# Work moved between engines around a second norm, a joint of two attention turns, and two expert routers

## The chip, the cores and the metric

The kernel runs on one core of a Trainium2 chip. The metric is the device time in microseconds of one execution, from the first to the last instruction and what lies around them; for the kernel before it is the median of three runs. The engines named below are PE (TensorE, with its weight loads as PEld), DVE (VectorE), ACT (ScalarE), POOL (GpSimd) and SP (SyncE, which only issues DMAs). Each runs its own list of instructions in the order in which it is written, and waits for others by semaphores.

## The reference, cut to what matters

The reference is a network of two layers, each an attention block and an expert block, every block with a modulated layer norm ahead and a gated residual behind it. Tokens: 4 batches of 512, of 128 numbers each.

```python
x = L0_attn_x
h = _layernorm(x) * (1 + ca) + sa
x = x + ga * _L0_attn_ref(h, ...)        # softmax attention with relative positions
h = _layernorm(x) * (1 + cb) + sb
x = x + gb * _L0_ffn_ref(h, ...)         # 14 experts, one for each token
h = _layernorm(x) * (1 + ca) + sa        # the "second norm" of this text
x = x + ga * _L1_attn_ref(h, ...)        # causal attention by features
h = _layernorm(x) * (1 + cb) + sb
x = x + gb * _L1_ffn_ref(h, ...)         # 8 experts, one for each token

# _L1_attn_ref, 16 heads of 8
q = (elu(q) + 1 + 1e-4) / sqrt(8);  k = elu(k) + 1 + 1e-4
num = einsum(q, cumsum(k * v));  den = einsum(q, cumsum(k)) + 1e-4
out = num / den                          # then Wout and a norm with gamma and beta

# both expert blocks: the router
assignments = argmax(x @ router_w)       # one expert for each of the 2048 tokens
```

## The kernel before, in words

The four batches are kept as 16 tiles of 128 tokens. PSUM has eight banks of 512 numbers a partition, called `W[0]` to `W[7]`; which bank a result goes to decides what it must wait for.

**The routers** (`router` on DVE, `route` on PE, run once per layer). PE makes the logits, DVE a one-hot row `r_one` of 16 columns for each token, in 16 tiles. To sort the tokens by expert, each token's rank in its expert is needed. PE makes two products with the one-hots of all tiles at once, 256 columns each: with a strict triangle (L1428), the tokens of the same expert ahead in the same tile, and with ones (L1429), the count of each expert in each tile. DVE copies the counts to SBUF (L844) and adds them up over the tiles in four doubling steps (`running`, L807), in a buffer `sums` whose first half POOL has cleared. The last of the running counts is each expert's total, from which DVE derives how many tiles of 128 rows it takes, where they begin, each token's position, and the list of tokens by tile. The list releases POOL's gathers; the tiles' experts release SP's weight loads.

**The second norm** (`combine`, `batch_norm` and `keep_values` on DVE). As each batch's expert results arrive, DVE scales and adds them, takes mean and variance, waits for ACT's square root (L1196), normalizes (L899), and then adds the bias to the values of the batch before (L907). PE turns a batch's four tiles into its own bank (L1242, `turn4`), ACT modulates it (L1198) into `h_all`, PE makes its values (L1511) into a bank of its own.

**The attention by features** runs in two turns of two batches (`HALVES`), each with eight steps of one tile (`STEPS`). At a turn's start come four projections of 512 columns, q and k of two batches (`QK`), into `W[0]` to `W[3]` (L1536). For each, ACT takes a Relu (`below`, L1205) and an Exp of it (L1207), and DVE a maximum (L996) and an addition (L999 or L1001). DVE also clears the running state (L990). PE turns each batch's k features (L1242) for ACT to keep; POOL lays out q by heads (L536). A step is then: weights on PE (L1529), masks on DVE (L1019) and POOL, the state's part (L1554) and the masked part (L1565), the state's update (L1571), a copy on ACT, a turn back, and on DVE the division by `den` (`normalize`, L1008 to L1012). The first turn's projections are issued when all four batches are normalized; the second turn's during the last step of the first, and ahead of the second turn's features DVE makes the last division of the first turn.

The lists `PE1`, `DVE1`, `ACT1` and `POOL1` at the top write each engine's order in this stage down; `nth` gives from them the semaphore count that an item stands for, so a list must say what the engine's code does.

Of the kernel before, what the change touches and what calls it, by code (L numbers as in the profile page):

```python
# [34 lines left out]
P = 128  # L35
# [74 lines left out]
for _k in HALVES:  # L110
    PE1 += [(_k, e) for e in ("turn0", "turn1", "a0")]
    DVE1 += [(_k, f"{e}{w}") for w in QK for e in ("max", "fin")]
    for _s in STEPS:
        PE1 += [(_k, f"out{_s}")] + ([(_k, f"sum{_s}")] if _s // 2 < CT - 1 else [])
        PE1 += [(_k, f"a{_s + 1}")] if _s + 1 in STEPS else ahead(_k, QK)
        PE1 += [(_k, f"t{_s}")]
        DVE1 += [(_k, f"m{n}_{_s}") for n in range(3)] + ([(_k, f"{e}{_s - 1}") for e in ("den", "rden", "at")] if _s else [])
        DVE1 += [(_k, f"state{_s}")] if _s // 2 < CT - 1 else []
    DVE1 += ahead(_k, ["zero"]) + [(_k, f"{e}{STEPS[-1]}") for e in ("den", "rden", "at")]
ACT1 = in_turn(lambda k: [f"{e}{w}" for w in QK for e in ("below", "exp")] + ["ktok0", "ktok1"] + [e for s in STEPS for e in (f"raw{s}", f"out{s}")])  # L120
# [20 lines left out]
def adaln_kernel(nc: bass.Bass, t: dict, out: bass.AP):  # L141
    with ExitStack() as ctx:
# [116 lines left out]
        sums = in_k4(0, 1024).rearrange("p (u c e) -> p u c e", u=2, e=EP)  # L259
# [204 lines left out]
        def _(pool):  # L464
# [23 lines left out]
            pool.memset(sums, 0.0)  # L488
# [62 lines left out]
        def _(dve):  # L551
# [260 lines left out]
            def router(n, E):  # L812
# [28 lines left out]
                def by_tile(i):  # L841
                    return sums[:, i].rearrange("p c e -> p (c e)")

                link(dve.tensor_copy(by_tile(0)[:, NT * EP:2 * NT * EP], W[1][:, 0:NT * EP]))  # L844
                s = running(by_tile, NT, EP)
                total = sums[:, s, 2 * NT - 1, :]

# [11 lines left out]
                                       sums[:, s, NT - 1:2 * NT - 1, :], ALU.add))  # L859
                link(dve.tensor_tensor(r_a[:, :, :], r_a[:, :, :], bc(n_tiles[:, :].unsqueeze(1), every), ALU.add))  # L860
# [42 lines left out]
            def keep_values(c):  # L903

                dve.wait_ge(v_proj, c + 1)
                for i in range(CT):
                    ins = dve.tensor_tensor(v_one[:, CT * c + i, :, 0:DK], W[4 + c][:, P * i:P * i + P].rearrange("p (h d) -> p h d", h=H),  # L907
                                            brow[:, 1, :].rearrange("p (h d) -> p h d", h=H), ALU.add)
                if c == B - 1:
                    ins.then_inc(v_done, 1)  # L910
# [65 lines left out]
            keep_values(B - 1)  # L976
            for k in HALVES:
# [14 lines left out]
                if k == 0:  # L992
                    half_begins(0)
                for i, w in enumerate(QK):
                    dve.wait_ge(a1, nth(ACT1, f"exp{w}", k))
# [7 lines left out]
                def normalize(s):  # L1003

                    u, c = s % 2, s // 2
                    pe(f"t{s}")
                    heads = W[4 + 2 * u].rearrange("p (h f) -> p h f", h=H)
                    done(dve.tensor_scalar(den[:, u, :], heads[:, :, DK], FEAT_EPS, None, ALU.add))  # L1008
                    at_step(f"den{s}")
                    done(dve.reciprocal(rden[:, u, :], den[:, u, :]))  # L1010
                    at_step(f"rden{s}")
                    done(dve.tensor_tensor(x_norm[:, cut(2 * CT * k + CT * u + c), :].rearrange("p c (h d) -> p (c h) d", h=H), heads[:, :, 0:DK],  # L1012
                                           bc(rden[:, u, :].unsqueeze(2), [P, H, DK]), ALU.mult))

                for s in STEPS:
# [5 lines left out]
                    if s:  # L1021
                        normalize(s - 1)
# [6 lines left out]
                normalize(STEPS[-1])  # L1029
# [18 lines left out]
        def _(act):  # L1048
# [143 lines left out]

            for c in range(B):
                four = slice(CT * c, CT * c + CT)
                act.wait_ge(b_mv, c + 1)
                act.activation(std[:, four], mean_var[:, four, 1], ACT.Sqrt, bias=eps).then_inc(b_std, 1)  # L1196
                act.wait_ge(ln_turn, 2 * B + c + 1)
                act.activation(h_all[:, c, :], W[c], ACT.Identity, scale=modx[:, 1, 1, c:c + 1], bias=modx[:, 1, 0, c:c + 1]).then_inc(ln_h, 1)  # L1198
            for k in HALVES:
# [3 lines left out]
                for i, w in enumerate(QK):  # L1203
                    act.wait_ge(p1, nth(PE1, w, k))
                    done(act.activation(feat[:, i, :], W[i], ACT.Relu, scale=-1.0, bias=bqk_less[:, i % 2:i % 2 + 1]))  # L1205
                    act.wait_ge(a1, nth(ACT1, f"below{w}", k))
                    done(act.activation(feat[:, i, :], feat[:, i, :], ACT.Exp, scale=-1.0))  # L1207
# [30 lines left out]
        def _(pe):  # L1238
# [175 lines left out]
            def route(n, E):  # L1414
# [90 lines left out]

            for c in range(B):
                pe.wait_ge(ln_norm, c + 1)
                turn4(W[c], lambda i: x_norm[:, CT * c + i, :], ln_turn)
                pe.wait_ge(ln_h, 2 * B + c + 1)
                for i in range(CT):  # L1510
                    ins = pe.matmul(W[4 + c][:, P * i:P * i + P], h_all[:, c, P * i:P * i + P], wT[:, 6, :], start=True, stop=True)  # L1511
                ins.then_inc(v_proj, 1)
            for k in HALVES:
# [19 lines left out]
                def projections(k):  # L1533

                    for i in range(len(QK)):
# [134 lines left out]
```

## Time and profile before

| | us |
|---|---|
| median of three runs (874.19, 874.33, 877.31) | 874.33 |
| the profiled execution | 871.41 |
| its span, first to last instruction | 869.6 |
| PE busy | 717.1 (82%) |
| DVE busy | 536.9 (62%) |
| ACT busy | 405.0 (47%) |
| POOL busy | 281.1 (32%) |
| mean granted TensorE clock, 1 is full speed | 0.906 |

The shares are means over stages that differ. The first attention ends at about 504 us; the first router is at 520 to 550, its experts up to 613, the second norm's batches at 608 to 634, the first turn at 634 to 682 and the second at 682 to 724, the second router at 753 to 779 and its experts up to the end. The changed lines run between 530 and 780.

How to read the rows further below: a time is in us from the span's start. In the chain of waits a row is start, length, and what the end of the execution hung on in that stretch; an entry such as "DVE k L844" is an engine, the tile it writes and its line. In the timeline a row gives start, busy length, engine, line, operation, what it writes from what, shapes and count, and in brackets how long the engine stood idle before it and who released it.

### The profile page before, as it was taken

To read this page: it belongs to the slowest core of one execution; us is meant where nothing else is said; L and a number is where in the kernel's file an instruction comes from. 1 tells how busy PE (TensorE), PEld (TensorE's weight loads), DVE (VectorE), ACT (ScalarE), POOL (GpSimd) and SP (SyncE) were. 2 spreads that over 40 slices of the span, in tenths; PEclk is the share of its full clock that TensorE was granted. 3 is DMA by queue.
4 is the path that set the end of the run, shared out by engine and by line. 5 is a ranking of instruction groups with operands and counts; after the bars stand their busy time and mean duration, and the time that the engine had idled before them with its cause. 6 is when DMAs were issued, how large, how long until landed. Compare 5 with 4: busy or idle time off the path is not lost.

```text
span 869.6 us, 21893 instructions
## 1 busy us (share of the span) xinstructions
PE 717.1 (82%) x8869; PEld 509.9 (59%) x8869; DVE 536.9 (62%) x1267; ACT 405.0 (47%) x961; POOL 281.1 (32%) x260
## 2 busy tenths in 40 slices
PE   3879999999999999999999954493489796518992
PEld 2356667666666666666666624473346464508992
DVE  5646766767667666666766577431846567763554
ACT  3736666665566556665566432142142423103441
POOL 0133333333334323333343000572525250015641
PEclk9989999999999999999999985698579898657996
DMA  8400004010030100303000031484100003118753
GB/s 315 106 10 2 2 3 99 3 25 2 2 96 5 26 3 2 81 19 93 2 2 3 12 142 49 111 192 64 37 1 2 1 2 122 49 27 279 238 147 109
DMA packets 35585, 53.99 MB, mean 62 GB/s; under 512 B 8304, under 2 KB 26736, under 8 KB 35104
## 3 DMA queue, kind: packets, MB, share of 16 engines
q1 hardware_dynamic: 27824, 43.99, 16.5%
q0 software_dynamic: 2912, 5.97, 3.5%
q10 hardware_dynamic: 4752, 2.64, 1.0%
q8 instruction: 72, 1.18, 0.6%
q14 instruction: 25, 0.20, 0.1%
HBM read 36.60 MB, written 7.60 MB: 51 GB/s over the span
## 4 chain that ended last, share of the span: by engine, by line
PE 69%; DVE 15%; DMA 5%; POOL 4%; issue 3%; ACT 2%; SPq 1%; DVEq 0%; ACTq 0%; POOLq 0%
PE banks L1242 16%; PE banks L1301 13%; PE banks L1308 8%; PE banks L1356 6%; PE banks L1337 6%; POOL rel_v L500 3%; PE banks L1456 3%; PE banks L1453 2%; PE banks L1466 2%; PE banks L1529 2%; PE banks L1565 2%; PE banks L1554 2%; PE banks L1275 2%; DMA rel_v<-tokens,tok_of 2%; DMA q<-q 1%
## 5 line engine op out<-in xcount | busy, mean ns | idle before, releaser
L681 DVE TENSOR_REDUCE neg_max<-banks 128x1 f32<-128x512 f32 x256 | 175.6, 686 | 150.5 <-PE banks L1308 150.2
L1103 ACT ACTIVATE probs<-banks,neg_max 128x512 f32<-128x512 f32 x256 | 176.0, 687 | 167.2 <-DVE neg_max L681 167.2
L478 POOL TENSOR_TENSOR qst<-q,cst_h 128x512 f16<-128x512 f16 x64 | 66.5, 1039 | 282.2 <-PE banks L1308 278.3
L1242 PE MATMUL banks<-cst,probs 128*128 128x128 f32 x1024 | 137.2, 273 | 4.7 <-DVE ring L676 3.3
L1301 PE MATMUL banks<-rel_k,q2st 128*128 128x512 f16 x512 | 133.6, 384 | 8.5 <-POOL q2st L482 8.5
L1242 PEld LDWEIGHTS banks<-cst,probs 128*128 128x128 f32 x1024 | 119.4, 141 | 34.2 <-issue 7.8
L482 POOL TENSOR_TENSOR q2st<-q,cst_h 128x512 f16<-128x512 f16 x64 | 87.7, 1371 | 18.9 <-DMA q<-q 18.9
L500 POOL DMA_INDIRECT rel_v<-tokens,tok_of x52 | 49.7, 956 | 136.0 <-DVE tok_of L882 62.3
L676 DVE COPY ring<-banks 128x512 f32<-128x512 f32 x128 | 87.1, 681 | 1.9 <-PE banks L1242 1.8
L1110 ACT COPY ring<-banks 128x512 f32<-128x512 f32 x128 | 74.1, 579 | 12.8 <-PE banks L1242 12.8
L1301 PEld LDWEIGHTS banks<-rel_k,q2st 128*128 128x128 f16 x512 | 39.7, 98 | 66.8 <-issue 35.9
L1308 PE MATMUL banks<-k,qst 128*32 128x512 f16 x1024 | 78.8, 384 | 0.0
L1337 PE MATMUL banks<-ring,rel_v 128*16 128x128 f32 x2048 | 78.1, 273 | 0.3 <-DVE ring L676 0.3
L1337 PEld LDWEIGHTS banks<-ring,rel_v 128*16 128x16 f32 x2048 | 54.4, 97 | 28.7 <-issue 0.9
L1356 PE MATMUL banks<-ring,v_all 128*32 128x128 f32 x2048 | 67.4, 273 | 0.2 <-issue 0.2
L1242 PE MATMUL banks<-cst,x_norm 128*128 128x128 f32 x96 | 23.9, 407 | 49.1 <-DVE x_norm L899 19.3
L1356 PEld LDWEIGHTS banks<-ring,v_all 128*32 128x32 f32 x2048 | 56.8, 110 | 0.9 <-issue 0.8
L1103 ACT ACTIVATION_READ_ACCUMULATOR probs<-banks,neg_max 128x1 f32 x256 | 49.6, 194 | 0.0
L1242 PEld LDWEIGHTS banks<-cst,x_norm 128*128 128x128 f32 x96 | 17.0, 214 | 54.0 <-DVE x_norm L899 20.4
L1456 PE MATMUL banks<-k,ring 128*128 128x128 f32 x300 | 45.1, 288 | 0.3 <-DVE k L938 0.2
L944 DVE SCALAR_TENSOR_TENSOR q<-banks,ring,q 128x128 f32<-128x128 f32 x92 | 25.9, 345 | 31.2 <-ACT q L1160 31.2
L1160 ACT ACTIVATE q<-banks,ring 128x128 f32<-128x128 f32 x92 | 26.2, 368 | 34.3 <-PE banks L1456 34.3
(205 smaller groups left out, 985.3 us busy)
## 6 DMA issues: line engine op xcount, KB each, us to landing
ring<-in_experts_dram SPq DMA_DIRECT2D x23, 516.0 KB, 4.5
q<-q SPq DMA_DIRECT2D x32, 256.0 KB
ring<-in_experts_dram SPq DMA_DIRECT2D x29, 129.0 KB, 3.4
rel_v<-in_rel_v_dram SPq DMA_DIRECT2D x1, 3584.0 KB, 16.3
tokens<-x_norm SPq DMA_DIRECT2D x8, 256.0 KB, 2.3
rel_v<-in_w_dram SPq DMA_DIRECT2D x1, 2048.0 KB, 7.9
results_by_expert<-k ACTq DMA_DIRECT2D x29, 64.0 KB, 3.4
ring<-in_w_dram SPq DMA_DIRECT2D x1, 1792.0 KB, 7.2
```

The lines of the kernel that those rows point to most:

```text
L482: pool.tensor_tensor(q2st[:, u], q2[:, lb % 2, :, :, lanes].rearrange("p h x l -> p x l h"), bc(m_query.unsqueeze(1).unsqueeze(3), shape), ...
L500: pool.indirect_dma_start(out=x_row[n][:, j, :], out_offset=None, in_=x_rows, in_offset=bass.IndirectOffsetOnAxis(ap=tok_of[:, j:j + 1], a ...
L676: dve.tensor_copy(p_t[:, slot_of(group_at(s)), :, b, :], W[2 + k % 2].rearrange("p (c m) -> p c m", c=CT)).then_inc(kept_dve, 1)
L681: dve.tensor_reduce(neg_max[:, n % 4:n % 4 + 1], scores_bank(n), AX.X, ALU.max, negate=True).then_inc(max_ready, 1)
L1103: act.activation(probs[:, n % 4, :], scores_bank(n), ACT.Exp, bias=neg_max[:, n % 4:n % 4 + 1], accum_out=row_sum[:, b, g:g + 1]).then_inc ...
L1110: act.copy(p_t[:, slot_of(group_at(s)), :, b, :], W[2 + k % 2].rearrange("p (c m) -> p c m", c=CT)).then_inc(kept_act, 1)
L1242: ins = pe.transpose(dst[:, P * c:P * c + P], src(c), ident[:, :])
L1301: pe.matmul(scores_bank(n), q2st[:, u, HQ * b:HQ * b + HQ].rearrange("p q l h -> p (q l h)"), rel_k[:, half, XW - L - QG * g:XW - QG * g], ...
L1308: ins = pe.matmul(scores_bank(n)[32 * q:32 * q + 32, :], qst[:, s % 2, HQ * b + q].rearrange("p l h -> p (l h)"), k4[:, b, q, :], start=Fa ...
L1337: ins = pe.matmul(W[7][32 * pair:32 * pair + 2 * DK, P * (g % UG):P * (g % UG) + P], rel_v[:, y:y + 2, :].rearrange("p y d -> p (y d)"), c ...
L1356: ins = pe.matmul(W[4][32 * q:32 * q + 32, P * b:P * b + P], v_all[:, CT * b + c, 32 * q:32 * q + 32], p_t[:, lo:lo + UG, c, b, 32 * q:32 ...
L1456: ins = pe.matmul(W[2 * (j % 2)][:, P * f:P * f + P], w1[:, u, P * f:P * f + P], xT[:, j % 2, :], start=True, stop=True)
```

## The change

Three things, in one edit.

Routers: the counts are no longer a product of their own with a doubling sum on DVE. PE accumulates, tile by tile, the ones-product of tile c's one-hot row into all columns of the tiles behind it, in the bank where the strict product already stands; so that bank holds the rank over all tiles, and 16 further columns the totals. DVE reads both there.

Second norm: values go to two banks in alternation, the norm's transposes to two others, so `W[0]` to `W[3]` are free early. PE issues the first turn's four projections behind batch 1's values. ACT takes the four Relus behind batch 2's modulation and the four Exps behind batch 3's square root, ahead of batch 3's modulation. DVE adds batch 3's value bias ahead of the fourth feature.

Joint of the turns: DVE makes the second turn's first two features before the first turn's last division.

```diff
-    DVE1 += [(_k, f"{e}{w}") for w in QK for e in ("max", "fin")]
+    DVE1 += [(_k, f"{e}{w}") for w in QK[:2] for e in ("max", "fin")]
+    DVE1 += [(_k - 1, f"{e}{STEPS[-1]}") for e in ("den", "rden", "at")] if _k else []
+    DVE1 += [(_k, f"{e}{w}") for w in QK[2:] for e in ("max", "fin")]
...
-ACT1 = in_turn(lambda k: [f"{e}{w}" for w in QK for e in ("below", "exp")] + ["ktok0", "ktok1"] + ...)
+ACT1 = in_turn(lambda k: ([f"{e}{w}" for w in QK for e in ("below", "exp")] if k else [f"{e}{w}" for e in ("below", "exp") for w in QK]) + ["ktok0", "ktok1"] + ...)
...
-            pool.memset(sums, 0.0)
...
-                link(dve.tensor_copy(by_tile(0)[:, NT * EP:2 * NT * EP], W[1][:, 0:NT * EP]))
-                s = running(by_tile, NT, EP)
-                total = sums[:, s, 2 * NT - 1, :]
+                total = W[0][:, EP * NT:EP * NT + EP]
...
                 link(dve.tensor_tensor(r_a[:, :, :], W[0][:, 0:NT * EP].rearrange("p (c e) -> p c e", e=EP),
-                                       sums[:, s, NT - 1:2 * NT - 1, :], ALU.add))
-                link(dve.tensor_tensor(r_a[:, :, :], r_a[:, :, :], bc(n_tiles[:, :].unsqueeze(1), every), ALU.add))
+                                       bc(n_tiles[:, :].unsqueeze(1), every), ALU.add))
...
-                    ins = dve.tensor_tensor(v_one[:, CT * c + i, :, 0:DK], W[4 + c][:, P * i:P * i + P]...
+                    ins = dve.tensor_tensor(v_one[:, CT * c + i, :, 0:DK], W[6 + c % 2][:, P * i:P * i + P]...
-                if c == B - 1:
-                    ins.then_inc(v_done, 1)
+                ins.then_inc(v_done, 1)
...
             combine(0)
-            keep_values(B - 1)
...
                 for i, w in enumerate(QK):
+                    if k and i == 2:
+                        normalize(STEPS[-1], k - 1)
+                    if k == 0 and i == 3:
+                        keep_values(B - 1)
                     dve.wait_ge(a1, nth(ACT1, f"exp{w}", k))
...
                 if k + 1 in HALVES:
                     half_begins(k + 1)
-                normalize(STEPS[-1])
+                else:
+                    normalize(STEPS[-1], k)
...
             for c in range(B):
                 four = slice(CT * c, CT * c + CT)
                 act.wait_ge(b_mv, c + 1)
                 act.activation(std[:, four], mean_var[:, four, 1], ACT.Sqrt, bias=eps).then_inc(b_std, 1)
+                if c == B - 1:
+                    for i in range(len(QK)):
+                        exponential(i, 0)
                 act.wait_ge(ln_turn, 2 * B + c + 1)
-                act.activation(h_all[:, c, :], W[c], ACT.Identity, scale=modx[:, 1, 1, c:c + 1], bias=modx[:, 1, 0, c:c + 1]).then_inc(ln_h, 1)
+                act.activation(h_all[:, c, :], W[4 + c % 2], ACT.Identity, scale=modx[:, 1, 1, c:c + 1],
+                               bias=modx[:, 1, 0, c:c + 1]).then_inc(ln_h, 1)
+                if c == B - 2:
+                    for i in range(len(QK)):
+                        below(i, 0)
...
-                one = r_one[:, :, :].rearrange("p c e -> p (c e)")
-                pe.matmul(W[0][:, 0:NT * EP], strict[:, :], one, start=True, stop=True)
-                pe.matmul(W[1][:, 0:NT * EP], ones[:, :], one, start=True, stop=True).then_inc(r_rank, 1)
+                pe.matmul(W[0][:, 0:NT * EP], strict[:, :], r_one[:, :, :].rearrange("p c e -> p (c e)"),
+                          start=True, stop=True, skip_group_check=True)
+                for c in range(NT):
+                    ins = pe.matmul(W[0][:, EP * (c + 1):EP * (NT + 1)].rearrange("p (c e) -> p c e", e=EP), ones[:, :],
+                                    bc(r_one[:, c:c + 1, :], [P, NT - c, EP]), start=False, stop=True, skip_group_check=True)
+                ins.then_inc(r_rank, 1)
...
             for c in range(B):
                 pe.wait_ge(ln_norm, c + 1)
-                turn4(W[c], lambda i: x_norm[:, CT * c + i, :], ln_turn)
+                turn4(W[4 + c % 2], lambda i: x_norm[:, CT * c + i, :], ln_turn)
                 pe.wait_ge(ln_h, 2 * B + c + 1)
+                if c >= 2:
+                    pe.wait_ge(v_done, c - 1)
                 for i in range(CT):
-                    ins = pe.matmul(W[4 + c][:, P * i:P * i + P], h_all[:, c, P * i:P * i + P], wT[:, 6, :], start=True, stop=True)
+                    ins = pe.matmul(W[6 + c % 2][:, P * i:P * i + P], h_all[:, c, P * i:P * i + P], wT[:, 6, :], start=True, stop=True)
                 ins.then_inc(v_proj, 1)
+                if c == 1:
+                    projections(0)
...
-                if k == 0:
-                    projections(0)
                 for u in range(2):
                     dv(f"fink{u}")
+                    if k == 0 and u:
+                        pe.wait_ge(v_done, B)
                     turn4(W[4 + 2 * u], lambda c: feat[:, 2 * u + 1, P * c:P * c + P], p1)
...
-                    if k == 0 and s == 0:
-                        pe.wait_ge(v_done, 1)
```

`below` and `exponential` hold the two ACT instructions that stood in the turn's loop, and `normalize` the three DVE instructions of the division, with the turn as an argument.

## Rows read from the trace of the kernel before

**Rows 1.** The page's chain that ended last: shares of the span by engine.
```profile
PE 69%; DVE 15%; DMA 5%; POOL 4%; issue 3%; ACT 2%; SPq 1%; DVEq 0%; ACTq 0%; POOLq 0%
```
**Rows 2.** Chain of waits, first router: start us, us, what.
```profile
535.87 0.23 PE banks L1429
...
536.18 0.43 DVE k L844
...
538.48 0.44 DVE k L848
...
541.32 0.43 DVE k L860
```
**Rows 3.** Timeline of PE and PEld in the first router.
```profile
535.47 0.10 PEld L1428 LDWEIGHTS banks<-k,cst_h 128*128 128x128 f16 x1 [3.21 <-DVE k L833]
535.47 0.39 PE L1428 MATMUL banks<-k,cst_h 128*128 128x256 f16 x1 [3.10 <-DVE k L833]
535.66 0.42 PE L1429 MATMUL banks<-k,cst_h 128*128 128x256 f16 x1
...
548.13 0.51 PEld L1432 LDWEIGHTS banks<-q 128*128 128x128 f16 x16 [12.53 <-DVE q L871]
548.13 0.61 PE L1432 MATMUL banks<-q 128*128 128x32 f16 x16 [12.06 <-DVE q L871]
```
**Rows 4.** Timeline of the batches and the first turn's start.
```profile
620.79 2.08 PE L1511 MATMUL banks<-wT,h_all 128*128 128x128 f32 x8 [0.87 <-ACT h_all L1198]
...
628.27 0.30 ACT L1196 ACTIVATE std<-mean_var,cst 128x4 f32<-128x4 f32 x1 [1.93 <-DVE mean_var L894]
...
628.82 1.11 DVE L899 TENSOR_SCALAR x_norm<-q,mean_var,rstd 128x128 f32<-128x128 f32 x4
...
631.14 0.78 ACT L1198 ACTIVATE h_all<-banks,modx 128x512 f32<-128x512 f32 x1 [2.57 <-PE banks L1242]
...
633.83 5.56 PE L1536 MATMUL banks<-h_all,wT 128*128 128x512 f32 x8
634.08 0.88 DVE L907 TENSOR_TENSOR rel_v<-banks,brow 128x128 f32<-128x128 f32 x4 [3.35 <-PE banks L1511]
...
636.03 0.91 DVE L990 MEMSET rel_v<- 128x1024 f32 x1 [1.07 <-PE banks L1536]
...
636.49 1.28 ACT L1207 ACT_TABLE_LOAD   x1
...
638.44 0.75 DVE L996 SCALAR_TENSOR_TENSOR q<-banks,bqk,q 128x512 f32<-128x512 f32 x1 [1.50 <-ACT q L1207]
...
643.47 0.66 PE L1242 MATMUL banks<-cst,q 128*128 128x128 f32 x4 [1.86 <-DVE q L1001]
```
**Rows 5.** Timeline of the joint between the turns.
```profile
679.23 0.63 ACT L1207 ACTIVATE q<-q 128x512 f32<-128x512 f32 x1
...
679.77 0.67 ACT L1205 ACTIVATE q<-banks,bqk_less 128x512 f32<-128x512 f32 x1
...
681.52 0.17 DVE L1008 TENSOR_SCALAR den<-banks 128x16 f32<-128x16 f32 x1 [1.85 <-PE banks L1242]
...
682.23 0.74 DVE L996 SCALAR_TENSOR_TENSOR q<-banks,bqk,q 128x512 f32<-128x512 f32 x1
...
687.13 1.11 PE L1242 MATMUL banks<-cst,q 128*128 128x128 f32 x4 [1.87 <-DVE q L1001]
```
**Rows 6.** Busy time by windows: engines' busy us (count), granted clock, DMA share, GB/s.
```profile
528.00:530.00 2.00, 2.00 (x11) 2.00 (x11) 0.00 (x0) 0.80 (x2) 0.00 (x0) 0.50 0.47 131
...
644.00:646.00 2.00, 2.00 (x12) 0.72 (x11) 0.28 (x1) 0.87 (x2) 0.54 (x1) 0.65 0.00 0
...
684.00:686.00 2.00, 0.66 (x4) 0.42 (x4) 1.93 (x5) 0.58 (x1) 1.04 (x1) 0.89 0.00 0
```
**Rows 7.** Chain of waits, weights of each turn's second step.
```profile
649.28 1.07 PE banks L1529 x8
...
693.77 1.07 PE banks L1529 x8
```

More of the change, by code:

```diff
@@ L118 @@
         DVE1 += [(_k, f"state{_s}")] if _s // 2 < CT - 1 else []
-    DVE1 += ahead(_k, ["zero"]) + [(_k, f"{e}{STEPS[-1]}") for e in ("den", "rden", "at")]
-ACT1 = in_turn(lambda k: [f"{e}{w}" for w in QK for e in ("below", "exp")] + ["ktok0", "ktok1"] + [e for s in STEPS for e in (f"raw{s}", f"out{s}")])
+    DVE1 += ahead(_k, ["zero"])
+DVE1 += [(HALVES[-1], f"{e}{STEPS[-1]}") for e in ("den", "rden", "at")]
+ACT1 = in_turn(lambda k: ([f"{e}{w}" for w in QK for e in ("below", "exp")] if k else [f"{e}{w}" for e in ("below", "exp") for w in QK]) + ["ktok0", "ktok1"] + [e for s in STEPS for e in (f"raw{s}", f"out{s}")])
 POOL1 = in_turn(lambda k: ["q0", "q1"] + [e for s in STEPS for e in [f"m{s}"] + ([f"q{s + 2}"] if s + 2 in STEPS else [])])
@@ L1001, in _ @@
                         done(dve.tensor_scalar(feat[:, i, :], feat[:, i, :], FEAT_EPS, None, ALU.add))
[L1003 to L1013, printed above, removed]
                 for s in STEPS:
@@ L1021, in _ @@
                     if s:
-                        normalize(s - 1)
+                        normalize(s - 1, k)
                     if s // 2 < CT - 1:
@@ L1190, in _, with below, exponential @@
             tile_steps(0)
+            def below(i, k):
+                act.wait_ge(p1, nth(PE1, QK[i], k))
+                act.activation(feat[:, i, :], W[i], ACT.Relu, scale=-1.0, bias=bqk_less[:, i % 2:i % 2 + 1]).then_inc(a1, 1)
+            def exponential(i, k):
+                act.wait_ge(a1, nth(ACT1, f"below{QK[i]}", k))
+                act.activation(feat[:, i, :], feat[:, i, :], ACT.Exp, scale=-1.0).then_inc(a1, 1)
             for c in range(B):
@@ L1201, in done @@
                     ins.then_inc(a1, 1)
[L1203 to L1207, printed above, removed]
+                for i in range(len(QK) if k else 0):
+                    below(i, k)
+                    exponential(i, k)
                 for u in range(2):
@@ L1503, in _, with projections @@
             tile_products(0)
+            def projections(k):
+                for i in range(len(QK)):
+                    pe.matmul(W[i], wT[:, 4 + i % 2, :], h_all[:, 2 * k + i // 2, :], start=True, stop=True).then_inc(p1, 1)
             for c in range(B):
                 pe.wait_ge(ln_norm, c + 1)
-                turn4(W[c], lambda i: x_norm[:, CT * c + i, :], ln_turn)
+                turn4(W[4 + c % 2], lambda i: x_norm[:, CT * c + i, :], ln_turn)
                 pe.wait_ge(ln_h, 2 * B + c + 1)
+                if c >= 2:
+                    pe.wait_ge(v_done, c - 1)
                 for i in range(CT):
-                    ins = pe.matmul(W[4 + c][:, P * i:P * i + P], h_all[:, c, P * i:P * i + P], wT[:, 6, :], start=True, stop=True)
+                    ins = pe.matmul(W[6 + c % 2][:, P * i:P * i + P], h_all[:, c, P * i:P * i + P], wT[:, 6, :], start=True, stop=True)
                 ins.then_inc(v_proj, 1)
+                if c == 1:
+                    projections(0)
             for k in HALVES:
@@ L1531, in weights @@
                     ins.then_inc(p1, 1)
-                def projections(k):
-                    for i in range(len(QK)):
-                        pe.matmul(W[i], wT[:, 4 + i % 2, :], h_all[:, 2 * k + i // 2, :], start=True, stop=True).then_inc(p1, 1)
-                if k == 0:
-                    projections(0)
                 for u in range(2):
                     dv(f"fink{u}")
+                    if k == 0 and u:
+                        pe.wait_ge(v_done, B)
                     turn4(W[4 + 2 * u], lambda c: feat[:, 2 * u + 1, P * c:P * c + P], p1)
```

15 lines of the change are left out of this document (11 added, 4 removed).

## The prediction

> **What bounds the kernel now.** I began with the chain of waits, as shares: it is 69% PE and 15% DVE [rows 1], and DVE's part is not spread evenly. Taken in order of time for the stretches that the change names, the chain shows three places where PE stands still while DVE or ScalarE works through a list of small instructions: the arithmetic of each router, the second norm's four batches with the first turn's features behind them, and the joint between the two turns. Then I read the timeline of each place, to see which engine is free there and when an operand is really ready, and last the granted clock by windows, because two of the three places end in a PE burst whose speed depends on what PE did before. What a change is worth here is the change of the moment at which PE gets its next long piece of work.
>
> The three parts lie one after the other, with stages between them that they do not touch, so what they gain adds up.
>
> **A. Running counts on PE, both routers.** Before, PE makes two f16 products of 256 columns; the second gives each tile's counts and holds the chain 0.23 us. DVE copies it (starts at 536.18) and adds four times, and reads the total at 538.48: five instructions in 2.30 us [rows 2]. The second router runs the same five a second time, at the same durations. One addition further down goes too, at 0.43 us and 0.02 to 0.03 us to the next [rows 2]: 0.46. DVE sheds 2.76 us in each router, all on the chain.
>
> PE gets 16 products in place of one, over 256, 240, ... 16 columns: 2176 columns. The two products of 256 columns start 0.19 us apart, 0.74 ns a column [rows 3]. The nearest row for many small ones is the sum of the tokens' rows: 16 products of 32 columns with a 128x128 f16 weight load each, whose loads all lie within 0.51 us, 1.0 ns a column [rows 3]. That makes 1.6 to 2.2 us; I take 1.8, since the mean product here is 136 columns wide, nearer the first row. Without the 0.19 of the old product, 1.6 us is added to the wait. The weights (ones) are loaded 16 times; I cost them at nothing because the 16 loads and 16 products of the row go by at 0.03 us a pair while one load alone takes 0.10 [rows 3]. If that cover is gone, 16 x 0.10 = 1.6 us come on top and each router loses 0.4. The total is now read from the bank, by an instruction whose cost I leave as it is: the copy out of a bank (0.43) and the comparison out of SBUF (0.44) take the same for 256 elements [rows 2]. GpSimd's clearing of the dropped buffer goes as well; it stood ahead of the routers, off the chain, and nothing is late for its going.
>
> A: 2.76 - 1.6 = 1.1 each, 2.2 us together (bounds -0.9 if loads show, 2.7 at 0.74 ns a column). After the first router everything hangs on the token list and moves with it; the same after the second.
>
> **B. Projections and exponentials among the batches.** Here the orders decide. Before, batch 3's norm on DVE starts at 628.82, its transposes and values follow, the projections run 633.83 to 639.39, ScalarE does a Relu, a table load and an Exp, and from 638.44 DVE does four max/finish pairs; PE's second key transposes start at 643.47 [rows 4]. From 628.82 that is 14.65 us.
>
> After, PE issues the projections right behind batch 1's values (620.79 + 2.08 = 622.87): same burst, same 5.56 us, to 628.4. Batch 2's transposes are queued behind them on PE. They took 0.66 where the clock is full [rows 4], as it will be after this burst: 629.1. ScalarE's modulation of batch 2 (0.78, the next starts 0.09 before its end) reaches 629.8, then the four Relus. One at 0.67, starting 0.09 before the end of the one ahead (an Exp at 679.23, of 0.63, is followed at 679.77) [rows 5], so 0.58 each: 632.1. **Only then** comes batch 3's square root on ScalarE, which in [rows 4] started at 628.27: the change puts it behind the Relus, and DVE waits for it with batch 3's norm, with nothing to do meanwhile. It starts at 632.1, so the norm starts at 632.65 instead of 628.82 (0.55 between them), and ends at 633.8.
>
> What then follows is DVE alone: batch 2's values 0.8 (four of 0.88 less overlap), the clearing of the state 0.91, and the four pairs with batch 3's values (0.8) between them. The pairs took 643.47 - 638.44 = 5.0 [rows 4]. 633.8 + 0.8 + 0.9 + 5.0 + 0.8 = 641.3. ScalarE's table load (1.28) and four Exps (0.54 apart) run 632.4 to 635.9 and the first ends at 634.3, ahead of the first max at 635.5; batch 3's modulation and values come behind the Exps and end at 636.6 + 2.1 = 638.7, just ahead of DVE's wait for them at about 639.1. So the second transposes start at 641.3 instead of 643.47: 2.2 us.
>
> From this comes the clock. The granted clock fell within 644 to 646 (mean 0.65; 1.00 is 2.4 GHz and 0.50 is 1.2 GHz) [rows 6]; PE's last long work had ended at 639.4. In the changed kernel that work ends at 628.4, and until 641.3 PE has only five short groups. I expect the second transposes at 0.50, as those of the second turn were: there they start at 687.13 and the second step at 693.77, 6.64 us, against 643.47 to 649.28, 5.81 us [rows 4, 5, 7]. The loss is 0.83. B: 2.2 - 0.8, I take 1.5 (my roundings of the overlaps are on the long side).
>
> The Trainium skill, page "TensorE: Matmul & The Clock Gate", section "HAM oscillation — how this bites in real kernels", says that pauses between bursts put TensorE back to its lower clock and that the next burst starts slow. It speaks against this part, and the trace agrees [rows 6, 7]; without it B would be 2.2.
>
> Bounds of B: if the projections run at 0.50 throughout they take 1.3 us more (eight pieces, 0.85 each at 0.50 where the 5.56 us were partly faster) and all after them is late, 0.2; if the clock is up early and kept, 3.4.
>
> **C. First features ahead of the division.** Before, DVE waits at the joint from the end of the clearing (679.67) to the last division at 681.52, 1.85 us, while the first Exp ended at 679.86 [rows 5]. After, two pairs run first: 679.9 + 2 x 1.2 = 682.3, then the division (681.52 to 682.23 and a little, 0.8), then two more pairs: 685.5. The second transposes started at 687.13: 1.6 us earlier. A wait for Exp on the way is next to nothing: with a Relu of 0.67 between them, starting 0.54 behind the one ahead, they come some 1.2 apart [rows 5], and so do the pairs. The division is late by 0.8, and its result is read after the second turn. The clock: it fell within 684 to 686 (0.89) [rows 6], so the second transposes are now on the edge: 0 to 0.8 more. C: 1.8 (1.6 to 2.4).
>
> **Sum.** 2.2 + 1.5 + 1.8 = 5.5 us. The profiled execution took 871.41, so 865.9; it lay 2.9 under the median of the three runs shown, 874.33, and from that the forecast is **868.8 us**.
>
> **Rivals.**
> 1. *The first turn starts cold and stays cold (slower).* In 528 to 530 PE was busy for the whole 2.00 us and the clock still stood at 0.50 [rows 6]: being busy does not raise it everywhere. If the thin work between the batches leaves PE at 0.50 into the attention steps, each us there costs half a us (transposes 1.11 against 0.66 [rows 4, 5]). It takes 11 us of it beyond forecast to eat 5.5; 16 us give 876.8. Against it: after 643 and after 687 the clock came back by the second step, whose products take 1.07 in both turns [rows 7].
> 2. *The 16 weight loads show.* A loses 0.9 instead of gaining 2.2: 868.8 + 3.1 = 871.9, no change. For it: a load alone takes 0.10 [rows 3], at the same weights each time. Against: the 16 pairs in 0.51. The Trainium skill, "TensorE: Matmul & The Clock Gate", section "LDWEIGHTS (loading the stationary operand)", makes the time of a load the columns over the clock; for 16 that would be an estimate of 1.7 us beside my 1.6. The row of hidden loads bears more.
> 3. *Batch 3's square root eats the whole of B.* It is the one new wait on the path: late projections or longer Relus shift it one to one. B is 0, perhaps with more clock loss: 870.3, within 0.5%.
> 4. *The clock holds.* Both second transposes meet it at full speed: 0.8 more in B and 0.6 in C, and 1 if the projections start warm: 866.5.
>
> **How the numbers follow.** Forecast 0.52 (867.2 to 870.4), rival 1 0.06, rival 2 0.08, rival 3 0.18, rival 4 0.16. A run can tell 0.5%, 4.4 us, from no change, that is below 870.0 for faster. From the forecast's share 0.42 lies below, from rival 4 all of it, from rival 3 0.07: 0.65. Slower by 0.5% is rival 1 alone with half of its size, and mistakes of the sum: 0.05. The rest, 0.30, is no change. The range runs from 865.0 (rival 4 with every bound on its side) to 872.6 (rival 2 with a little of rival 3).
>
> **What would show it.** A: from the first product's start to the comparison with the tile starts 2.3 us in place of 3.0 in the first router [rows 2, 3], 16 products some 0.11 us apart on average, loads under them. B: the projections start at batch 1's values; DVE idle some 3.8 us ahead of batch 3's norm, released by the square root; that idle missing would make B larger, a longer one is rival 3. Clock 0.50 when the second transposes start. C: DVE not idle between the clearing and the first max, and 5.8 us from the clearing's end to the second transposes instead of 7.5. Wrong altogether: PE's products further apart than 0.15 us, or the first turn's early steps twice as long.

## The result and the profile after

The changed kernel took 865.33 us (median of four runs, 863.8 to 866.44) beside 875.54 for the kernel before; the ratio is 0.9877, with a 95% interval of 0.9845 to 0.9908. It is faster, as forecast, but by about twice as much: 0.9877 of the 874.33 from which the forecast started is 863.6, below the range's lower end of 865.0. (The median of 865.33 itself lies just inside the range, but it stands beside a kernel before that came out 1.2 us longer than that base.) Run again later beside other runs of the kernel before, the changed kernel gave 867.41 and a ratio of 0.9918 (0.9889 to 0.9947). So the gain lies between 8 and 14 us by the first comparison and between 5 and 10 by the second. What the stages show, further down, is 8.6, which lies in both; the 1.6 us by which the first comparison's medians exceed it are not accounted for.

The two profiled executions differ by much less: 871.41 us before, 866.44 after. The page of the changed kernel, its span, busy times and the chain's shares by engine:

```profile
span 864.6 us, 21942 instructions
PE 721.4 (83%) x8899; PEld 514.3 (59%) x8899; DVE 531.3 (61%) x1255; ACT 404.2 (47%) x961; POOL 279.8 (32%) x259
PE 70%; DVE 14%; DMA 5%; POOL 4%; issue 3%; ACT 2%; SPq 1%; DVEq 0%; ACTq 0%; POOLq 0%
```

DVE has 12 instructions fewer, six in each router, and is busy 5.6 us less; PE has 30 products more, 15 in each router. The shares alone say little: what matters is where these lie.

**The first router**, timeline of the changed kernel (start, busy us, engine, line, what; in brackets the idle time ahead and its releaser):

```profile
536.67 0.40 PE L1440 MATMUL banks<-k,cst_h 128*128 128x256 f16 x1 [3.11 <-DVE k L834]
536.68 2.10 PEld L1443 LDWEIGHTS banks<-k,cst_h 128*128 128x128 f16 x16
536.86 2.02 PE L1443 MATMUL banks<-k,cst_h 128*128 128x256 f16 x16
538.99 0.42 DVE L844 TENSOR_TENSOR k<-banks,cst 128x256 f32<-128x256 f32 x1 [1.79 <-PE banks L1443]
```

The 16 products (2.02 us) and their 16 weight loads (2.10 us) run side by side, 0.13 a pair; DVE waits 1.79 us and then starts at once with the comparison. From the first product to it are 2.32 us, against 538.48 - 535.47 = 3.01 before [rows 2, 3].

**The batches and the first turn's start**, timeline of the changed kernel:

```profile
623.09 5.28 PE L1525 MATMUL banks<-h_all,wT 128*128 128x512 f32 x8
...
628.85 0.78 ACT L1209 ACTIVATE h_all<-banks,modx 128x512 f32<-128x512 f32 x1 [5.43 <-PE banks L1255]
629.53 2.41 ACT L1194 ACTIVATE q<-banks,bqk_less 128x512 f32<-128x512 f32 x4
...
631.80 0.32 ACT L1204 ACTIVATE std<-mean_var,cst 128x4 f32<-128x4 f32 x1
...
632.15 0.18 DVE L892 RECIPROCAL rstd<-std 128x4 f32<-128x4 f32 x1 [3.49 <-ACT std L1204]
632.37 1.12 DVE L894 TENSOR_SCALAR x_norm<-q,mean_var,rstd 128x128 f32<-128x128 f32 x4
...
635.26 0.63 DVE L1005 SCALAR_TENSOR_TENSOR q<-banks,bqk,q 128x512 f32<-128x512 f32 x1
...
640.85 1.11 PE L1255 MATMUL banks<-cst,q 128*128 128x128 f32 x4 [1.58 <-DVE q L1010]
```

Look at the queue on ACT: modulation of batch 2, which waits for PE to get through the projections, then four Relus, and only then batch 3's root, for which DVE has stood idle 3.49 us. Batch 3's norm is later than before (632.37 against 628.82 [rows 4]), and yet the second transposes are earlier (640.85 against 643.47).

**The joint of the turns**, timeline of the changed kernel:

```profile
678.51 0.75 DVE L1005 SCALAR_TENSOR_TENSOR q<-banks,bqk,q 128x512 f32<-128x512 f32 x1 [0.22 <-ACT q L1199]
...
680.88 0.17 DVE L992 TENSOR_SCALAR den<-banks 128x16 f32<-128x16 f32 x1
...
681.58 0.74 DVE L1005 SCALAR_TENSOR_TENSOR q<-banks,bqk,q 128x512 f32<-128x512 f32 x1
...
683.96 0.66 PE L1255 MATMUL banks<-cst,q 128*128 128x128 f32 x4 [2.28 <-DVE q L1010]
...
689.71 1.14 PE L1554 MATMUL banks<-ring,q 32*128 32x512 f32 x8
```

DVE waits 0.22 us for the first Exp where it waited 1.85 for the transposes ahead of the division [rows 5]. The transposes at 683.96 take 0.66, at the full clock, where those of before took 1.11; in one of the three further executions of the changed kernel they took 1.12.

**Stages side by side.** The most useful view is none of these alone but the length of the same stretch in every profile, taken from the starts of the same rows in each timeline. "Without" are the profiles of kernels that lack the part in question, "with" those that have it:

| stretch, us | without the part | with it |
|---|---|---|
| A: first router's first product to the first gather | 15.31, 15.30, 15.31, 15.30 | 14.17, 14.16, 14.15, 14.15, 14.15 |
| A: the same in the second router | 15.46, 15.45, 15.45, 15.46 | 14.31, 14.30, 14.32, 14.29, 14.30 |
| B: batch 1's norm to the second transposes | 25.83, 25.74, 25.82, 25.53 | 22.77, 22.52, 21.66, 21.84, 22.73 |
| B: from there to the second step's weights | 5.74, 6.79, 5.80, 6.70 | 6.98, 4.74, 6.48, 4.73, 6.96 |
| C: first turn's last transposes to the second turn's second | 6.24, 6.24, 6.24, 6.24 | 4.45, 4.45, 4.45, 4.44, 4.45 |
| C: from there to the second step's weights | 6.57, 6.63, 6.39, 6.15 | 5.75, 5.96, 6.14, 4.73, 5.75 |

Stretch B starts with batch 1's norm, in the first profile of the kernel before the row

```profile
617.64 1.11 DVE L899 TENSOR_SCALAR x_norm<-q,mean_var,rstd 128x128 f32<-128x128 f32 x4
```

"Without" begins each time with the first profile of the kernel before, then its second; the others are kernels with another part alone. "With" begins with the first profile of the changed kernel, then the kernel with this part alone, then the changed kernel in three further executions. By their means A gives 1.15 in each router, B 3.4 ahead of the transposes and 0.3 behind, C 1.8 and 0.8: 2.3 + 3.7 + 2.6 = 8.6 us, 1.0% of the time. A, the first row of B and the first row of C are firm: no value with the part comes near one without it. The second rows of B and C, 1.1 us of the 8.6, are differences of means of stretches that scatter by up to 2.3 us, and rest on four and five profiles.

The first entries of the table add up to 6.7 us for the first pair of profiles. Their spans differ by 5.0; stretches that the change does not touch were 2.1 us longer in the second of them: 1.2 up to the first router, and 0.9 among the experts, from the first gather to the first gather of results.

The scatter in the first row of B has one source. The four projections took 5.28, 5.03, 4.16, 4.34 and 5.24 us in the five profiles "with", in the order of the table; the stretch less these times is 17.49 or 17.50 us in each. The changed kernel thus pays for the projections one to one, and how long they take is a matter of when the clock rises within them. Without the part, projections of 4.21 to 5.56 us left the stretch at 25.53 to 25.83.

### The profile page after: what moved, and what is told of

Same layout as the page of the kernel before. It is cut to its first block, busy times and chain, and to the rows that moved or that the text cites. A ratio compares the mean times of both kernels' runs of the same rounds, so it can differ in the third digit from the quotient of the medians.

```text
span 864.6 us, 21942 instructions
## 1 busy us (share of the span) xinstructions
PE 721.4 (83%) x8899; PEld 514.3 (59%) x8899; DVE 531.3 (61%) x1255; ACT 404.2 (47%) x961; POOL 279.8 (32%) x259
## 4 chain that ended last, share of the span: by engine, by line
PE 70%; DVE 14%; DMA 5%; POOL 4%; issue 3%; ACT 2%; SPq 1%; DVEq 0%; ACTq 0%; POOLq 0%
PE banks L1255 16%; PE banks L1314 13%; PE banks L1321 8%; PE banks L1369 6%; PE banks L1350 6%; POOL rel_v L501 3%; PE banks L1472 3%; PE banks L1469 3%; PE banks L1482 2%; PE banks L1554 2%; PE banks L1583 2%; PE banks L1288 2%; PE banks L1574 2%; DMA rel_v<-tokens,tok_of 2%; DMA q<-q 1%
## 5 line engine op out<-in xcount | busy, mean ns | idle before, releaser
L1255 PE MATMUL banks<-cst,x_norm 128*128 128x128 f32 x96 | 23.2, 398 | 48.3 <-DVE x_norm L894 18.4
```

Of the source, the lines that this page charges most:

```text
L1255: ins = pe.transpose(dst[:, P * c:P * c + P], src(c), ident[:, :])
```

## The experiments

Two things were open: whether the three parts add up to what was measured or one of them hides more, and why the profiles say 5 us and the timed runs 7 to 10.

**The kernel before, once more** (no edit).

> The kernel before, unchanged, for the spread of its executions and a second profile. Theory 1 (scatter outside the change): its timed runs lie over 870 to 877, and where this profile differs in length from the first one, the difference sits in stages that the change does not touch: the first attention and what leads up to the first router, or the experts. Theory 2 (a changed stage is often slower than in the first profile): the difference sits between 615 and 695 or in a router, by 3 us or more, for example with the granted clock at 0.50 in a first attention step of the turn.

Its twelve runs lay over 873.17 to 880.52, median 876.09; 35 further runs of the same kernel beside them over 871.73 to 880.29, median 877.08. The first profile's 871.41 is below all of them, and the runs reach higher than the 870 to 877 that theory 1 expected. The second profile has a span of 873.8 us, 4.2 longer than the first. Of that, 1.2 us lie ahead of the first router, 2.0 in the stretch from the first gather to the first gather of results (53.42 against 51.38), and 1.05 between the first turn's second transposes and its second step (6.79 against 5.74). So theory 1 has most of it: 3.2 us lie outside the changed lines. In a changed stage it is 1 us, by the clock, and not the 3 of theory 2.

The experts' stretch is worth a look, since the changed kernel does not touch it. It took 51.38 us in the first profile of before and 52.25 to 54.51 in all thirteen others. Busy time by windows at its end (the window and its length, then PE, PEld, DVE, ACT, POOL in us with counts, then the granted clock, DMA share, GB/s): first the kernel before,

```profile
594.00:596.00 2.00, 2.00 (x18) 1.87 (x16) 0.74 (x4) 0.88 (x3) 0.00 (x0) 1.00 0.25 72
```

and then the kernel with part C alone, where the last gathered tiles arrive within a microsecond of the same time:

```profile
594.00:596.00 2.00, 1.53 (x7) 1.53 (x8) 0.58 (x2) 0.16 (x1) 0.00 (x0) 0.50 0.50 115
596.00:598.00 2.00, 2.00 (x12) 2.00 (x11) 0.49 (x2) 0.70 (x3) 0.00 (x0) 0.50 0.19 57
```

In the first profile of before the last tiles met the full clock (18 products in the window), in the other they met half of it (7, then 12). The clock is not the whole of the 3.1 us between the two: the last write of results took 2.61 us in the chain of the second and 1.53 in that of the first. The first profile was the shortest execution of the kernel seen, for reasons outside the change.

**The parts alone.** Each is the hunks of the diff that belong to it, and nothing else.

```diff
# routers alone
+                total = W[0][:, EP * NT:EP * NT + EP]
+                for c in range(NT):
+                    ins = pe.matmul(W[0][:, EP * (c + 1):EP * (NT + 1)]...
# batches alone
+                if c == 1:
+                    projections(0)
+                if c == B - 2:
+                    for i in range(len(QK)):
+                        below(i, 0)
# joint alone
+                    if k and i == 2:
+                        normalize(STEPS[-1], k - 1)
```

> Only part A, the running counts on PE in both routers. Theory 1: 2.3 us faster, 0.997, with 1.14 us less from the first product to POOL's first gather in each router. Theory 2 with A as its place: 5 us or more, 0.994 or lower, although the router itself is only 1.1 us shorter, the rest at what follows.

Measured: 873.54, ratio 0.9967 (0.9949 to 0.9985); 14.16 and 14.30 us in the two routers' stretches. Theory 1 holds, and the interval excludes theory 2's 0.994.

> Only part B, projections and exponentials among the second norm's batches. Theory 1: 1.8 us faster, 0.998: second transposes 3.1 us earlier behind batch 1's norm, of which 1.2 us go to the lower clock by the second step. Theory 2 with B as its place: 5 us or more, 0.994 or lower.

Measured: 872.64, ratio 0.9960 (0.9935 to 0.9984). The transposes are 3.2 us earlier as expected; the clock, which was to take 1.2 back, was full in this execution and gave 1.5 more (27.26 us from batch 1's norm to the second step, against 31.6 to 32.5 without). The interval holds theory 1's 0.998 and, barely, theory 2's 0.994; by the stages B gives 3.7 us on the mean.

> Only part C, two features ahead of the division. Theory 1: 1.6 to 2.6 us faster, 0.997 to 0.998, the end of it depending on the clock at the second transposes. Theory 2 with C as its place: 5 us or more, 0.994 or lower.

Measured: 873.16, ratio 0.9965 (0.9945 to 0.9984); the two stretches of C took 4.45 and 5.96 us, 2.3 less than the means without the part. Theory 1 holds.

The three gains, 0.33%, 0.40% and 0.35%, add up to 1.08%, between the changed kernel's 1.23% and 0.82%. None reaches the 5 us of theory 2, though the interval of B does (0.9935 is 5.7 us), so a large gain hidden in one part is unlikely and not excluded for B; each interval also holds the value that the stages give (0.26%, 0.42%, 0.30%).

**The changed kernel again** (no edit).

> The changed kernel again, beside the same runs of before as the next three. Theory 1 (the parts add): A 2.2, B 3.2 and C 2.4 us by their stages, 7.8 us or 0.991 of the kernel before. Theory 2 (the first comparison's 0.988 is the true size, the parts help one another): 10 us or more. The profile: 14.2 us from the first product to POOL's first gather, 22.8 from batch 1's norm to the second transposes, 4.45 from the division's transposes to the second turn's second transposes, all as in the first profile; what differs are the stretch from that gather to the first results' gather (51 to 55) and the stretch from the second transposes to the second step (4.7 to 7.0).

Measured: 867.41, ratio 0.9918 (0.9889 to 0.9947), profiled at 866.06. Theory 1: the interval holds its 0.991 and excludes theory 2's 10 us by a hair only (0.9889 is 9.7). One stretch was not as said: batch 1's norm to the second transposes took 21.66, not 22.8. The chain of this execution shows why:

```profile
623.26 3.95 PE banks L1525 x8
```

The projections hold the chain for 3.95 us where they took 5.07 in the first profile of the changed kernel: the clock rose earlier within the burst (in the window 624 to 626 it was 0.96 on the mean here and 0.50 there).

**Batch 3's root ahead of the Relus.**

```diff
                 act.activation(std[:, four], mean_var[:, four, 1], ACT.Sqrt, bias=eps).then_inc(b_std, 1)
                 if c == B - 1:
+                    for i in range(len(QK)):
+                        below(i, 0)
                     for i in range(len(QK)):
                         exponential(i, 0)
...
-                if c == B - 2:
-                    for i in range(len(QK)):
-                        below(i, 0)
```

> The changed kernel with batch 3's square root ahead of the four Relus on ACT instead of behind them. Theory 1 (the root's place is what part B pays): DVE's idle time ahead of batch 3's norm falls from 3.5 to about 1.3 us, but the first maximum then waits for the first Exp: second transposes 1.1 us earlier than in the changed kernel. Rival (the Relus and Exps are the path, the root is not): second transposes at the same place, no gain.

Measured: 865.68, ratio 0.9904 (0.9873 to 0.9936), not told apart from the changed kernel. Its timeline:

```profile
629.87 0.18 DVE L892 RECIPROCAL rstd<-std 128x4 f32<-128x4 f32 x1 [0.46 <-ACT std L1204]
...
634.13 0.75 DVE L1005 SCALAR_TENSOR_TENSOR q<-banks,bqk,q 128x512 f32<-128x512 f32 x1 [1.06 <-ACT q L1199]
...
638.49 0.89 DVE L902 TENSOR_TENSOR rel_v<-banks,brow 128x128 f32<-128x128 f32 x4 [0.62 <-PE banks L1533]
```

The wait for the root falls from 3.49 to 0.46 us, and two new ones take its place: 1.06 for the first Exp, and 0.62 for batch 3's values, whose modulation still stands behind the Exps on ACT. Batch 1's norm to the second transposes: 21.72, against 22.25 as the mean of the changed kernel's four. Part of that is the projections, 4.55 us here: less their time the stretch is 17.17, against 17.49 and 17.50. The root's place costs 0.3 us, not the 1.1 of theory 1 nor the 3.5 that DVE stands still for it: ACT's list was the path with or without it, as the rival said.

**PE kept at work.** Two products more, whose results nothing reads.

```diff
+                if c == B - 1:
+                    pe.matmul(W[4], wT[:, 4, :], h_all[:, 0, :], start=True, stop=True)
                 pe.wait_ge(ln_h, 2 * B + c + 1)
...
                 for u in range(2):
+                    if k == 0 and u:
+                        pe.matmul(W[5], wT[:, 4, :], h_all[:, 0, :], start=True, stop=True)
                     dv(f"fink{u}")
```

> The changed kernel with two extra projections into banks that are free, whose results nothing reads: one behind batch 3's transposes, one between the two turns of the keys. Theory 1 (the clock falls because PE stands still, and costs about 1 us on average by the second step): clock 1.00 at the second transposes or soon behind, second transposes to second step 4.2 to 5.3 us instead of 7.0, the whole 1 us faster or, with the 0.3 to 0.9 us by which the extra products hold up the ones behind them, the same. Rival (the clock does not follow): 6 to 7 us as before, and 0.5 to 1 us slower.

Measured: 865.78, ratio 0.9898 (0.9868 to 0.9928). PE's timeline:

```profile
634.83 1.91 PE L1531 MATMUL banks<-h_all,wT 128*128 128x512 f32 x2
...
639.44 1.11 PE L1562 MATMUL banks<-h_all,wT 128*128 128x512 f32 x2
...
641.23 0.66 PE L1255 MATMUL banks<-cst,q 128*128 128x128 f32 x4 [0.68 <-DVE q L1010]
...
645.96 1.14 PE L1556 MATMUL banks<-ring,q 32*128 32x512 f32 x8
```

The transposes take 0.66 instead of 1.11 and the second step comes after 4.73 us instead of 6.98. The extra products hold nothing up that DVE waits for: the stretch from batch 1's norm less the projections is 17.50, as without them. Four executions more, two of the changed kernel and two of this one, were to say whether that was chance:

> The changed kernel once more, for one more profile of the clock at the first turn's start. From the second transposes to the second step it took 6.98 and 6.48 us, and 4.74 in the kernel with part B alone. Theory 1 (thin work leaves the clock to chance): again somewhere in 4.7 to 7.0. Rival (a fixed loss, as forecast): 6.4 to 7.0.

> As the run before it, a further profile of the changed kernel: 4.7 to 7.0 us from the second transposes to the second step if it is chance, 6.4 to 7.0 if it is a fixed loss.

> The kernel with the two extra projections once more. Theory 1 (work ahead of the transposes holds the clock): again 4.7 us from the second transposes to the second step. Rival (its first profile was chance too): 6 us or more here or in the next.

> As the run before it: 4.7 us from the second transposes to the second step if the extra work holds the clock, 6 us or more if the first was chance.

From the second transposes to the second step the changed kernel took 4.73 and 6.96 us (its whole time 862.49 and 866.76), the one with extra products 4.74 both times (864.7 and 862.3). Windows of the changed kernel, the execution with 6.98 and then the one with 4.73, in the columns of the windows above:

```profile
640.00:642.00 2.00, 1.15 (x8) 0.82 (x8) 0.76 (x2) 0.00 (x0) 1.04 (x1) 0.50 0.00 0
...
646.00:648.00 2.00, 2.00 (x38) 1.37 (x42) 0.06 (x1) 0.47 (x1) 0.98 (x1) 0.76 0.03 8
```

```profile
638.00:640.00 2.00, 0.51 (x4) 0.42 (x4) 1.40 (x4) 0.53 (x1) 0.49 (x1) 1.00 0.00 0
640.00:642.00 2.00, 2.00 (x17) 1.17 (x16) 0.71 (x2) 1.17 (x2) 0.60 (x2) 1.00 0.00 0
```

The same program meets half or full clock at the same place, and with the extra work it met the full clock in three executions of three. That the extra work is the reason is not shown: of the seven profiles that have part B without it, four had 4.73 or 4.74 as well (one of four of the changed kernel, and one each of part B alone, of the root first and of the order below). And the second turn, ahead of which nothing was added, also came after 4.73 or 4.74 us in these three executions, where other kernels with part C took 4.73 to 6.82. The expected microsecond in the whole time is not shown; the intervals overlap.

**The order mended.** Relus on ACT as each projection lands; the root right behind them and ahead of batch 2's modulation; on DVE the state cleared ahead of batch 2's values, and batch 3's values only behind the four features.

```diff
+                if c == B - 2:
+                    for i in range(len(QK)):
+                        below(i, 0)
+                    root(B - 1)
...
+                        if c == B - 1:
+                            dve.wait_ge(p1, nth(PE1, QK[0], 0))
+                            dve.memset(state, 0.0).then_inc(v1, 1)
...
-                    if k == 0 and i == 3:
-                        keep_values(B - 1)
...
+                if k == 0:
+                    keep_values(B - 1)
                 for s in STEPS:
...
-                        pe.wait_ge(v_done, B)
+                        pe.wait_ge(v_done, B - 1)
...
+                        if k == 0 and s == 1:
+                            pe.wait_ge(v_done, B)
```

> The changed kernel with the waits reordered: Relus on ACT as the projections land and ahead of batch 2's modulation, batch 3's root behind them and ahead of that modulation, the state's clearing on DVE ahead of batch 2's values, batch 3's values behind the features (hidden under the first step's products). Theory 1: batch 3's norm about 2.8 us earlier than in the changed kernel, clearing and one batch of values off the path, the second transposes 4 us earlier; ratio to the kernel before 0.986 to 0.988. Rival (the transposes and the clock of PE bound it): second transposes at most 2 us earlier, 0.990.

Measured: 863.27 (862.75 to 864.87), ratio 0.9867 (0.9842 to 0.9893), against 867.41 and 0.9918 for the changed kernel beside the same runs. The two intervals touch, but each of its six runs is shorter than each of the seven of the changed kernel beside them (865.61 to 872.88). Its timeline:

```profile
626.05 0.69 ACT L1195 ACTIVATE q<-banks,bqk_less 128x512 f32<-128x512 f32 x1 [1.63 <-PE banks L1532]
...
630.48 0.29 ACT L1206 ACTIVATE std<-mean_var,cst 128x4 f32<-128x4 f32 x1
...
631.01 1.11 DVE L894 TENSOR_SCALAR x_norm<-q,mean_var,rstd 128x128 f32<-128x128 f32 x4
...
632.29 0.91 DVE L924 MEMSET rel_v<- 128x1024 f32 x1 [0.16 <-issue]
...
638.62 0.88 DVE L902 TENSOR_TENSOR rel_v<-banks,brow 128x128 f32<-128x128 f32 x4
...
638.76 0.66 PE L1262 MATMUL banks<-cst,q 128*128 128x128 f32 x4 [0.18 <-DVE q L1009]
```

Batch 3's values on DVE now lie beside the second transposes instead of ahead of them, and from batch 1's norm to those it is 19.68 us, 2.6 less than the mean of the changed kernel; expected were 4. In this execution the projections were slow (5.75 us), and the Relus wait for each of them (1.63 us ahead of the first): with the root and ACT's list mended, PE's projections set the pace. By the 17.5 us above, the changed kernel would have taken some 23.2 with projections as slow (an estimate), so the order is worth about 3.6 there. It moves four things at once; what each of them gave was not separated.

## Why the prediction was wrong

- **A was right.** 1.1 us in each router was forecast and 1.14 and 1.15 measured, of them 0.69 ahead of the comparison in the first router, where 0.70 was forecast. The 16 products take 1.83 us on the chain, 0.11 each, with their loads beside them. Rival 2 falls with that: of the 1.6 us that 16 loads of 0.10 would have added, the trace shows none on the path. The Trainium skill, page "TensorE: Matmul & The Clock Gate", section "LDWEIGHTS (loading the stationary operand)", has a load's time go by its columns. The 16 loads here (2.10 us) do not contradict that, since they lie under the products; but the 16 of [rows 3], of as many columns each, lie within 0.51 us though one alone takes 0.10, and there the measurement decides.
- **B's mechanism was right ahead of the transposes, its size was not.** The new wait was named and sized (3.8 us of idle DVE forecast, 3.49 found). DVE's share from batch 3's norm to the second transposes was forecast as 8.65 us and took 8.48. What was mis-sized is the term up to that norm. 632.65 - 617.64 = 15.0 us behind batch 1's norm were forecast, and 13.2 to 14.3 measured in four executions. The term held the projections at 5.56 us, as in the row of before, where they took 4.16 to 5.28 (0.8 less on the mean); and it added them behind the whole of the values' time and the transposes behind the whole of theirs, which is 0.4 too much. Hence 2.2 us forecast, 3.4 measured. Of the roundings that I noted as on the long side, only 0.1 went into the sum.
- **The clock's price in B is the step that failed.** I charged 0.83 us because the first turn of before met the full clock and the changed one would not. But the row it was taken from was one execution. Without the part that stretch took 5.74 to 6.79 us and with it 4.73 to 6.98; the means are 6.26 and 5.98, each known to some half a microsecond. Without the part two of four profiles were at the long end, with it three of five: no loss that the change brought shows. With the charge gone and the wait resized, B is 3.7, not 1.5, and above the upper bound of 3.4 that I gave it. The Trainium skill's section "HAM oscillation — how this bites in real kernels", on the same page, warns of a slow next burst after pauses; here that happened in three of the changed kernel's four executions and in one of the two profiles of the kernel before, so it could not be charged to the change alone. By the stages the forecast was some 3 us short: about 1.3 by the time up to the second transposes, 1.1 by this charge and 0.8 by C.
- **C was right in kind and short by the clock.** DVE's 1.6 us were 1.8; the clock's 0 to 0.8, of which I took 0.2, came to 0.8 by the means. C is 2.6, and I had 1.8. The 0.6 by which the clock gave more than I took rest on means of four and five profiles.
- **One number looks right by luck.** I took the forecast from the first profile (871.41 to 865.9), and carried its 2.9 us under the median over as if they were a constant. They were the luck of that execution; they do not change the gain that was forecast. The changed kernel's own profiles lie near its medians (866.44 and 866.06 beside 865.33 and 867.41), so 865.9 looks close to them, but only because a gain 3 us too small met a base that was 3 to 6 us too short.
- **The rivals.** Rival 1 did not come: the clock was up by the second step in every profile. Rival 3 did not come, since the late root cost 0.3 us; but its note that late projections shift B one to one is what the profiles show, only with projections that were shorter. Rival 4, 866.5, was the nearest, and its reason, the clock, was by the means the larger part of what I had left out of B and C: about 2.5 of some 3 us, of which 0.8 is the clock within the projections.
- **What stays open.** The stages' 8.6 us, taken from 874.33, would come to 865.7. That the first comparison gave more is not explained by any stage.

## What to carry to other kernels

One profile is one execution: before a duration from it is used as a price, above all that of a burst after a pause, take the same stretch from a second profile, since here it moved by 2 us with no line changed. An engine's idle time behind a new wait is not its cost: DVE stood 3.5 us for the root and mending that gave 0.3, because the next item of the releaser's list was due as late. When work is moved into an idle stretch, put each instruction where its operand is ready, not behind the item that stood there first; the mended order took 4 us more off than the change by the medians of the runs side by side.

## What the runs showed of the hardware that was not expected

The granted clock at one place of one program differs between executions: in the changed kernel the first turn's second transposes met 0.50 in three executions and 1.00 in one, which by the second step is 6.48 to 6.98 or 4.73 us, and the four projections took 4.16 to 5.28 us, which shifted all behind them one to one. The experts' stage, which no version changes, took 51.4 to 54.5 us from its first gather, in part by the clock at its end. Sixteen f16 products of 256 down to 16 columns that add into the same bank, each with its own weight load, run at half clock in 1.83 us on the chain, 0.84 ns a column.
